# A six-layer graph network on one core: reciprocal roots and the last scaling moved between engines

### Which function is being tuned?

```python
# first layer (L0)
out  = relu(x @ Wl + bl + agg @ Wr + br)          # agg: mean of the neighbours' rows
x    = layernorm(x + out / (norm(out, axis=1) + 1e-6))
# second layer (L1): a gated recurrent unit, two layer norms
# third layer (L2)
x    = layernorm(x + x @ w_self.T + b_self + mean_neigh @ w_neigh.T + b_neigh)
# fourth to sixth layer (CV1, CV2, CV3): sums scaled by degrees, W1, W2, W3;
# the first two with pairnorm and gelu, and at the very end
x    = layernorm(x + conv3(...))
# layernorm(v) = (v - mean) / sqrt(var + 1e-5), row by row
```

### What does the change do?

In the first, third and last layer the reciprocal root of the layer norm is made by ScalarE's square root (epsilon as its bias) and VectorE's reciprocal; the first layer's norm is made by ScalarE's square root too. GpSimd raises to powers only in the second, fourth and fifth layer. The final scaling of the last layer is done by ScalarE, that of the first and third by VectorE for two of the four pieces and by ScalarE for the other two. In the first layer VectorE makes the shift after the residual. A semaphore of the short spill loop is split in two.

```diff
@@ GpSimd, step of a layer
-                    j = k.back(LEAD)
-                    if ph == L0:
-                        if j.back(4).exists() or j.back(6).exists():
-                            power(ph, j)
-                    elif j.back(4).exists():
-                        power(ph, j.back(4))
+                    j = k.back(LEAD + 4)
+                    if ph in (CV1, CV2) and j.exists():
+                        power(ph, j)
@@ ScalarE
                 last.then_inc(stage["squared"], 1)
+                if ph == L0:
+                    after(act, "squared", ph, k)
+                    nc.scalar.activation(root_n[:, k.slot, :], pow_in[:, k.slot, 0:A], ACT.Sqrt).then_inc(stage["norm_root"], 1)
+
+            def deviation(ph, k):
+
+                after(act, "aggr", ph, k)
+                nc.scalar.activation(sigma[:, k.slot, :], mv[:, k.slot, :, 1], ACT.Sqrt, bias=eps_ln[:, 0:1]
+                                     ).then_inc(stage["deviation"], 1)
+
+            ON_ACT = {L0: (2, 3), L2: (2, 3), CV3: (0, 1, 2, 3)}
+
+            def finish(ph, k):
+
+                after(act, "shifted", ph, k)
+                after_stores(act, ph, k.back(R))
+                if ph == L0:
+                    after(act, "summed", ph, k.back(R))
+                rs_ = rsd if ph == L2 else rs
+                for a in ON_ACT[ph]:
+                    last = nc.scalar.activation(sub(result_of(ph, k), a), sub(res_of(ph, k), a), ACT.Identity,
+                                                bias=nb[:, k.slot, a:a + 1], scale=rs_[:, k.slot, a:a + 1])
+                last.then_inc(stage["result_act"], 1)
...
+                    if ph in NORMED and k.back(FINAL[ph]).exists():
+                        deviation(ph, k.back(FINAL[ph]))
                     if k.back(1).exists():
                         turned_out(ph, k.back(1))
+                    if ph in NORMED and k.back(FINAL[ph]).exists():
+                        finish(ph, k.back(FINAL[ph]))
 
                 if ph in (CV1, CV2):
                     nc.scalar.preload_act_table(ACT.Gelu)
+                else:
+                    nc.scalar.preload_act_table(ACT.Sqrt)
@@ VectorE
+            def rstd_known(ph, k):
+
+                after(dve, "deviation", ph, k)
+                V.reciprocal(rs[:, k.slot, :], sigma[:, k.slot, :]).then_inc(stage["rstd_known"], 1)
@@ VectorE, finish
-                for a in range(A):
+                for a in range(2 if ph in (L0, L2) else A):
@@ VectorE, dense_relu (first layer)
                     if j.exists():
-                        after_power(dve, L0, j, 1)
-                        shift(L0, j, mv, rstd(L0, j), nb)
-                    if late.exists():
-                        variance_eps(L0, late, mv, 1)
+                        rstd_known(L0, j)
                     if early.exists():
                         residual_scaled(L0, early)
+                    if j.exists():
+                        after(dve, "rstd_known", L0, j)
+                        shift(L0, j, mv, rs[:, j.slot, :], nb)
                     if j.exists():
                         finish(L0, j)
@@ VectorE, dense_normed (third and last layer)
                     if j.exists():
-                        after_power(dve, ph, j, 1)
+                        rstd_known(ph, j)
+                        after(dve, "rstd_known", ph, j)
...
-                    if late.exists():
-                        variance_eps(ph, late, mv, 1)
...
-                    if j.exists():
+                    if ph == L2 and j.exists():
                         finish(ph, j)
```

More of the change, by code:

```diff
@@ L48 @@
 NORM_EPS = {L0: 1e-6, CV1: 1e-8, CV2: 1e-8}
-PAIR = {L0: (4, 6), L1: (7, 9)}
+PAIR = {L1: (7, 9)}
 ALL = tuple(range(6))
@@ L62 @@
     "squared": (L0, CV1, CV2),
-    "powered": ALL,
+    "powered": (L1, CV1, CV2),
+    "norm_root": (L0,),
+    "deviation": (L0, L2, CV3),
     "norm_eps": (L0, CV1, CV2),
@@ L69 @@
     "aggr": (L0, L1, L2, CV3),
-    "var_eps": (L0, L1, L2, CV3),
+    "var_eps": (L1,),
+    "rstd_known": (L0, L2, CV3),
     "rstd_dis": (L2,),
@@ L73 @@
     "gelued": (CV1, CV2),
-    "result": ALL,
+    "result": (L0, L1, L2, CV1, CV2),
+    "result_act": (L0, L2, CV3),
     "summed": (L0,),
@@ L273, in build @@
         rsd = sb("rsd", [P, R, A])
+        root_n = sb("root_n", [P, R, A])
+        sigma = sb("sigma", [P, R, A])
+        rs = sb("rs", [P, R, A])
+        eps_ln = sb("eps_ln", [P, 1])
         nb = sb("nb", [P, R, A])
@@ L299, in build @@
                                                     ("list_hot", "prefixed", "ranked", "seated", "placed"))
-        over_matched, over_turn, over_landed, over_summed, over_out, over_added, over_chosen, over_cleared = (sem(n) for n in (
-            "over_matched", "over_turn", "over_landed", "over_summed", "over_out", "over_added", "over_chosen", "over_cleared"))
+        over_matched, over_turn, over_landed, over_scaled, over_summed, over_out, over_added, over_chosen, over_cleared = (sem(n) for n in (
+            "over_matched", "over_turn", "over_landed", "over_scaled", "over_summed", "over_out", "over_added", "over_chosen", "over_cleared"))
         class Blk:
@@ L323, in after, with after_result @@
                 eng.wait_ge(stage[name], k.b + (base(name, ph) + 1))
+        def after_result(eng, ph, k):
+            if ph != CV3:
+                after(eng, "result", ph, k)
+            if ph in (L0, L2):
+                alone(eng)
+            if ph in (L0, L2, CV3):
+                after(eng, "result_act", ph, k)
         def after_power(eng, ph, k, part):
@@ L480, in store_result @@
             def store_result(ph, k):
-                after(sp, "result", ph, k)
+                after_result(sp, ph, k)
                 alone(sp)
@@ L526, in _ @@
             pool.memset(inv_n[:, :], 1.0 / N)
+            pool.memset(eps_ln[:, :], LN_EPS)
             pool.memset(powers[:, 0, :], 0.5)
@@ L568, in spill @@
                                             bass.IndirectOffsetOnAxis(ap=over_to[:, 0:1], axis=0)
-                                            ).then_inc(over_landed, 16)
+                                            ).then_inc(over_scaled, 16)
                     pool.wait_ge(over_out, c + 1)
@@ L753, in spill @@
                     pe.wait_ge(over_matched, c * 6 + 2)
-                    pe.wait_ge(over_landed, c * 32 + 32)
+                    pe.wait_ge(over_landed, c * 16 + 16)
                     nc.tensor.matmul(bank[1][:, 0:P], over_equal[:, :], over_rows[:, :], start=True, stop=True
@@ L807, in column_sums @@
             def column_sums(k):
-                after(pe, "result", L0, k)
+                after_result(pe, L0, k)
                 w = inv_n[:, 1:2] if k.last() else inv_n[:, 0:1]
@@ L921, in spill @@
                     act.wait_ge(over_summed, c + 1)
-                    act.wait_ge(over_landed, c * 32 + 32)
+                    act.wait_ge(over_scaled, c * 16 + 16)
                     nc.scalar.activation(over_sum[:, :], bank[1][:, 0:P], ACT.Copy, scale=over_scale[:, which:which + 1]
@@ L949, in squares @@
                     rows = r[:, k.s3, :]
-                room = k.back(-PAIR[L0][0]).slot if ph == L0 else k.slot
                 for a in range(A):
                     last = nc.scalar.activation(junk_sq[:, k.two, a, :], sub(rows, a), ACT.Square,
-                                                accum_out=pow_in[:, room, a:a + 1])
+                                                accum_out=pow_in[:, k.slot, a:a + 1])
                 last.then_inc(stage["squared"], 1)
+                if ph == L0:
[16 more added lines that the diff above has]
+                last.then_inc(stage["result_act"], 1)
             def keep_product(k):
                 after(act, "product", L2, k)
-                after(act, "result", L2, k.back(R))
+                after_result(act, L2, k.back(R))
                 nc.scalar.copy(res_of(L2, k), product_bank(L2, k)[:, :]).then_inc(stage["residual"], 1)
@@ L1400, in norm_eps @@
             def norm_eps(ph, k):
-                after_power(dve, ph, k, 0)
-                V.tensor_scalar(nrm_e[:, k.slot, :], rstd(ph, k, 0), NORM_EPS[ph], None, ALU.add).then_inc(stage["norm_eps"], 1)
+                if ph == L0:
+                    after(dve, "norm_root", ph, k)
+                    norm = root_n[:, k.slot, :]
+                else:
+                    after_power(dve, ph, k, 0)
+                    norm = rstd(ph, k, 0)
+                V.tensor_scalar(nrm_e[:, k.slot, :], norm, NORM_EPS[ph], None, ALU.add).then_inc(stage["norm_eps"], 1)
+            def rstd_known(ph, k):
+                after(dve, "deviation", ph, k)
+                V.reciprocal(rs[:, k.slot, :], sigma[:, k.slot, :]).then_inc(stage["rstd_known"], 1)
             def norm_inv(ph, k):
@@ L1420, in residual_scaled @@
                     after(dve, "squared", ph, k)
-                    after(dve, "result", ph, k.back(R))
+                    after_result(dve, ph, k.back(R))
```

(27 more changed lines are left out.)

### Where does the old version spend its time?

One profiled execution on the slowest core, in us unless ns is written; L12 is line 12 of the kernel. 1 busy time (PEld: TensorE's weight loads), 2 busy tenths in 40 slices (PEclk: granted clock), 3 DMA queues, 4 the chain that ended last, 5 costly groups with the idle time before them and its releaser, 6 DMA issues.

```text
span 4433.1 us, 100015 instructions
## 1 busy us (share of the span) xinstructions
PE 3354.8 (76%) x21526; PEld 2647.5 (60%) x21770; DVE 3978.6 (90%) x16619; ACT 2111.3 (48%) x6875; POOL 2831.0 (64%) x2804
## 2 busy tenths in 40 slices
PE   2887862999979888888887599967666577756666
PEld 1333212999976555555554488866666566756666
DVE  8888996999977999999999699968888699979999
ACT  0000001777745555555555355547666577743332
POOL 0000002777757888888887566658898688866664
PEclk9767986999989999999999799989999899988997
DMA  9300003555542222222221366647677688867775
GB/s 366 123 1 1 0 0 65 167 167 168 168 129 72 84 78 81 83 83 75 83 83 42 125 199 196 195 149 236 232 238 238 219 281 285 286 208 233 232 233 177
DMA packets 369016, 673.83 MB, mean 152 GB/s; under 512 B 66028, under 2 KB 70118, under 8 KB 368754
## 3 DMA queue, kind: packets, MB, share of 16 engines
q1 hardware_dynamic: 329746, 593.07, 40.5%
q0 software_dynamic: 39008, 78.21, 7.3%
HBM read 438.49 MB, written 232.57 MB: 151 GB/s over the span
## 4 chain that ended last, share of the span: by engine, by line
DVE 36%; PE 23%; issue 17%; POOL 15%; ACT 4%; DVEq 2%; DMA 2%; POOLq 1%; ACTq 0%; SPq 0%
POOL rows_in L600 7%; POOL pow_out L621 7%; DVE arena L1461 5%; DVE bn L1372 5%; PE bank L803 4%; PE bank L801 4%; ACT arena L939 3%; DVE nb L1393 2%; PE bank L783 2%; PE bank L780 2%; PE bank L775 2%; DVE arena L1579 2%; DVE arena L1364 2%; DVE mv L1379 2%; DVE arena L1354 2%
## 5 line engine op out<-in xcount | busy, mean ns | idle before, releaser
L621 POOL TENSOR_TENSOR pow_out<-pow_in,powers 128x4 f32<-128x4 f32 (+1 forms) x592 | 915.8, 1547 | 486.6 <-DVE pow_in L1388 444.8
L600 POOL DMA_INDIRECT rows_in<-y,idx_now x588 | 621.6, 1057 | 142.7 <-issue 106.8
L930 ACT ACTIVATE arena<-bank,scale_all 128x128 f32<-128x128 f32 x1960 | 562.1, 372 | 284.8 <-PE bank L764 280.6
L764 PE MATMUL bank<-rows_in,arena 128*128 128x128 f32 x3920 | 563.3, 290 | 140.2 <-DMA rows_in<-y,idx_now 106.4
L764 PEld LDWEIGHTS bank<-rows_in,arena 128*128 128x128 f32 x3920 | 508.3, 203 | 169.1 <-issue 167.4
L803 PE MATMUL bank<-straight,arena 128*128 128x128 f32 x3136 | 489.0, 287 | 88.1 <-DVE arena L1432 76.4
L1461 DVE TENSOR_SCALAR arena<-arena,pow_out,nb 128x128 f32<-128x128 f32 x1176 | 492.0, 482 | 0.3 <-issue 0.2
L600 POOL DMA_INDIRECT rows_in<-x,idx_now x392 | 411.0, 1048 | 97.0 <-issue 94.3
L939 ACT COPY arena<-bank 128x512 f32<-128x512 f32 x490 | 293.3, 598 | 361.6 <-PE bank L783 361.2
L803 PEld LDWEIGHTS bank<-straight,arena 128*128 128x128 f32 x3136 | 457.7, 204 | 12.0
L562 POOL DMA_INDIRECT over_rows<-in_x_dram,over_idx_now x1 | 1.2, 1178 | 721.2 <-issue 721.2
(11 more groups left out here) (284 smaller groups left out, 9005.2 us busy)
## 6 DMA issues: line engine op xcount, KB each, us to landing
arena<-y SPq DMA_DIRECT2D x388, 256.0 KB
arena<-spill_even SPq DMA_DIRECT2D x294, 256.0 KB
arena<-spill_odd SPq DMA_DIRECT2D x294, 256.0 KB
y<-arena SPq DMA_DIRECT2D x291, 256.0 KB
x<-arena SPq DMA_DIRECT2D x194, 256.0 KB
arena<-x SPq DMA_DIRECT2D x194, 256.0 KB
spill_even<-arena SPq DMA_DIRECT2D x1, 25344.0 KB, 67.6
spill_odd<-arena SPq DMA_DIRECT2D x1, 25344.0 KB, 132.3
```

Source lines behind the costliest of these rows:

```text
L600: pool.indirect_dma_start(rows_in[:, k.slot, t, :], None, SOURCE[ph], bass.IndirectOffsetOnAxis(ap=idx_now[:, k.slot, t:t + 1], axis=0)).t ...
L621: pool.tensor_tensor(pow_out[:, j.slot, lo:hi], pow_in[:, j.slot, lo:hi], exponents[:, lo:hi], ALU.pow).then_inc(stage["powered"], 1)
L764: last = nc.tensor.matmul(sub(sum_bank(ph, k), a), hot_of(k, a // 2)[:, a % 2 * P:(a % 2 + 1) * P], rows_in[:, k.slot, a // 2, :], start=T ...
L930: last = nc.scalar.activation(sub(u[:, k.s3, :], a), sub(sum_bank(ph, k), a), ACT.Copy, scale=scale_col(SCALE[ph][0], k, a))
```

### What were the times without the change?

| | us |
|---|---|
| median of 3 executions | 4421.64 |
| lowest, highest | 4418.22, 4425.33 |
| the profiled execution, its own time | 4434.83 |
| span of its profile | 4433.1 |

### What was predicted before the run?

The prediction took VectorE to bound the last layer and TensorE the first and third: 4421.6 - 73 (last layer) + about 3 (first) + 0 (third) gives 4352 us, range 4325 to 4405.

### Did it help?

Faster: a run takes 2.9% less time than it did.

The changed kernel took 4298.71 us (median of 5 executions, 4293.1 to 4375.3) against 4421.64 us before: a ratio of 0.9712 (95% interval 0.9697 to 0.9726), 123 us less. The changed kernel has two levels, 4290 to 4299 us and 4366 to 4375 us over all its executions; the ratio is that of the lower one, and the execution that was profiled, 4375.3 us, is of the upper one.

The account below looks back on a forecast made before the run.

Parts of the forecast that it names:

- the last layer: Last layer: VectorE stops being the limit, 5.07 us a block becomes 4.3, 0.75 us less in 98 blocks, 73 us.
- the first layer: First layer: TensorE-bound, so VectorE's relief buys nothing; ScalarE's added work fits narrowly; 0 to +10 us.
- The transfers: Last layer: transfers become the next limit, at 277 GB/s against 232, giving 4.25 us a block.
- The third layer: Third layer: bound by TensorE like the first, with more room on ScalarE; change of 0 us.
- the strongest way to the other side: First layer: root-and-shift loop at 6.2 us a block loses 70 us, last layer gains 26; 4466 us; slower given 0.08.
- GpSimd's powers are off the path everywhere: All layers: GpSimd's powers do not set the pace; no term for them in the sum.

### Why was the prediction right in its direction and wrong in its size?

The forecast was 4352 us, between 4325 and 4405; the time was 4298.71 us. The measured 123 us are three parts: the last layer -73 us and the first layer +24 us, each measured by a run of its own, and -74 us, the distance between the changed kernel's two levels, which is put down to the fourth layer, where the change touches nothing. The forecast had the first right, the second too small and the third not at all. At the upper level the changed kernel took 4366 to 4375 us, inside the forecast range; three of the five first executions were of the lower level, and so their median is. (In later repeats the upper level lay 56 us below the kernel before, where -73 and +24 make 49; the cause of these 7 us is open. The fifth layer's sums took 386 us there in place of 397.)

**The last layer: right, 73 us forecast and 73 us measured.** With the change in the last layer alone, and VectorE's loop there moved by 14 idle instructions so that it has no stops, as in the changed kernel, the time was 4351.99 us against 4425.34. VectorE had been busy 98% there, and the four scalings moved to ScalarE, which had room: 5.07 us a block became 4.27 (4.3 forecast). The reason given for stopping there was not the right one. The transfers were said to take over as the limit at 277 GB/s; VectorE is still busy 191.33 of 200 us, 4.08 us a block where 3.8 had been reckoned, and the fifth layer after moves 295 GB/s from 3600 to 3800 us, so that 277 was no ceiling. That the block times agree is luck in part. 1.18 us were subtracted, by the busy times of the groups; 0.90 went. Neighbouring groups overlap: in the last layer of the kernel before a scaling of 1.11 us began at 4100.79 us and the next operation at 4101.81, so that taking it away frees 1.02.

**The third layer: right, nothing.** Its sums take 455 us before and after; TensorE is busy 182.0 of 200 us before and 187.6 after (2600 to 2800 us).

**The first layer: the loop was seen but put down as unlikely.** The forecast was 0 to +10 us, because ScalarE waited 1.57 us a block and the new work of about 1.1 us would fit in. The work fits, the order does not: ScalarE makes the root behind its squares, VectorE waits 57.2 us per 400 us for it, makes the shift behind the residual, and ScalarE waits 43.7 us for the shift before it can scale. About 5.5 us a block became about 5.8. Making the root at the start of ScalarE's step, with nothing else altered, brought 5.5 us back and 24 us with it (4345.43 against 4369.16 us). The forecast named this loop as the strongest way to the other side, at 6.2 us a block, and left it out of the sum.

**The step that failed: only the touched layers were summed.** The forecast said that GpSimd's powers are off the path everywhere, and put the untouched layers at nothing. In the fourth layer the powers are on the path, in the kernel before and at the changed kernel's upper level. This is the chain of the work that ended last, in the fourth layer of the kernel before (start, us, what):

```profile
3202.28 2.16 POOL pow_out L621
3204.44 0.16 POOL idx_now L593
...
3204.76 0.92 POOL rows_in L600
...
3206.56 0.96 POOL rows_in L600
3207.55 2.17 POOL pow_out L621
```

GpSimd goes round with hardly a rest: power, indices, two gathers, power. Where VectorE's one-hot compare falls into the power, the power takes 2.16 us and the round 5.27, and VectorE stands still 0.94 us until the power comes: 57.2 us from 3000 to 3420 us. Five such rounds follow one another, then three shorter ones (4.81, 4.07 and 4.80 us; in the last two the power meets no compare), and then the long ones come back: 40.05 us for 8 blocks. In the changed kernel without its fifth and sixth layer the powers fell beside VectorE's scaling and residual and none met a compare, each round took 4.12 to 4.14 us, and VectorE was busy 200.00 of 200 us: 98 blocks in 400 us in place of 475. All four executions of that program took the same time (3425.6 to 3429.5 us).

The kernel before has the long rhythm in its trace, and all of its executions took 4410 to 4438 us. The changed kernel was at one of two levels: 4366 to 4375 us in thirteen executions, 4290 to 4299 us in seven, nothing between. That its lower level is the short rhythm is inferred; no trace of the whole kernel at that level exists. Three things speak for it. The sizes agree: 74 us between the medians 4369.16 and 4294.95, 75 us between the traces. The first three layers alone took 2990.6 to 2994.9 us every time, so that the levels lie behind them. And TensorE's granted clock over the whole execution was 0.916 to 0.923 in the thirteen and 0.922 to 0.928 in the seven. Worked out as (1 - clock) x span that is 355 and 319 us on the mean, 37 us less; in the four traces at the upper level the fourth layer (3005 to 3475 us) holds 32 to 45 us of it, the fifth 9 to 15 and the last 1 to 6, and with four layers alone the fourth (3005 to 3405 us) holds 4. The clock tells which layer differs, not why.

The main cause of the measured outcome is thus twofold: VectorE's relief in the last layer, 73 us, shown by a run; and the short rhythm of GpSimd and VectorE in the fourth layer, 74 us, inferred, which the change did not aim at and does not bring reliably. The first layer took 24 us back. Repeats of the changed kernel gave a ratio of 0.9876 and 0.9867 at the upper level and 0.9702 at the lower. What tips the layer into one rhythm or the other was not found: the same program, with the same instructions in the same places, ran at both levels.

### What carries over to other kernels?

Before work is moved to an engine with room, look for where in its step the result is made and who waits for it: the same root cost 24 us behind the squares and nothing at the start of the step. In a pipeline of fixed orders a layer can have two rhythms; irregular intervals between equal blocks in a trace (4.07, 4.81 and 5.27 us from power to power in the fourth layer here) were the sign, and a kernel changed elsewhere may run in the other one, so a change's gain should be read by layers and from more than one set of executions. When the parts of a change do not add up, compare the loops' places in the program too: here 49 us hung on 14 instructions.

### What did the runs show that was not expected?

The place of a loop in VectorE's program has a price: with 14 idle instructions ahead of it the last layer lost its stops and the kernel took 4351.99 us in place of 4401.35. About five packets of instructions of 8.2 KB were read again per turn of a loop of the first or last layer that touched four pieces of 128 instructions, none for one that touched three, and a stop took 1.7 to 4.5 us. In the first layer of the kernel before, a stop of 2.1 to 2.9 us per turn was hidden: its sums took 526 us with the stops, and as long in the changed kernel with ScalarE's root made early, which has none. In the run with the stops TensorE's granted clock in the last layer was 0.91, and 1.00 without them.

In the fourth layer a power of 128x4 numbers on GpSimd took 1.04 to 1.19 us, and 2.16 us with a one-hot compare of VectorE beginning 0.65 us into it; in the fifth layer of the kernel before, with the compare beginning 0.99 us into it, 1.63 us.
